# The gate's steps of each half moved and gathered, with a second buffer for expert weights

### What does this kernel compute?

```python
x = x + attention(layernorm(x), ctx, ctx)       # softmax over 128 keys, then Wo
xf = layernorm(x)
rn = layernorm(xf) * ln_gamma + ln_beta
probs = softmax(rn @ gate_w.T)                  # 8 experts
rw, sel = top_k(probs, 2)
comb = sum(one_hot(sel, 8) * rw[..., None], axis=1)
h = gelu(einsum('nc,efc->enf', xf, w1))         # every expert, exact GELU
y = einsum('enf,ecf->enc', h, w2)
x = x + einsum('enc,ne->nc', y, comb)
```

### What was edited?

In the batch loop, ScalarE copies the turned maxima of a batch between the two exponentials of the batch before it, not at the end of the loop body two batches ahead; VectorE makes the maxima before the reciprocal; TensorE turns the maxima before the next scores and, up to the last two batches, projects earlier. The first half's gate products stand ahead of the last batch's products; the gate exponential stands behind the last batch's second exponential; VectorE does the first half's logits and all three stages of weights in one go. The norm of the last two batches (`third_norm`) moves from ScalarE to VectorE, and GpSimd leaves out their scaled mean. The second half's gate steps stand in units 4 to 6 (before: 4 to 9). The second half's expert weights go into `q_res`, so that its four loads wait for no weighing, and no load waits for the one before it.

```diff
--- before.py
+++ after.py
@@ -74,7 +74,9 @@
         k_res = sb("k_res", [P, G, B, S], BF16)
         q_res = sb("q_res", [P, G, B, S], BF16)
 
-        cb = k_res[:, :, :, :].rearrange("p g b n -> p (g b n)").bitcast(F32).rearrange("p (e n) -> p e n", n=N)
+
+        cb = [r[:, :, :, :].rearrange("p g b n -> p (g b n)").bitcast(F32).rearrange("p (e n) -> p e n", n=N)
+              for r in (k_res, q_res)]
 
 
         v_z = sb("v_z", [P, LEAD + B * H * VW])
@@ -158,7 +160,7 @@
             sem(n) for n in ("rstd3_done", "lg_mm", "gate_step", "lexp_done", "comb_done"))
         w1_in, w2_in, wh_done, w1_done, w2_done = (sem(n) for n in ("w1_in", "w2_in", "wh_done", "w1_done", "w2_done"))
         cT_done, cT_sb, comb_out = sem("cT_done"), sem("cT_sb"), sem("comb_out")
-        cb_in = sem("cb_in")
+        cb_in = [sem(f"cb_in{n}") for n in range(UNITS // 2)]
         f1_done, gelu_done, hhi_done, hlo_done, f2_done, yw_done, yT_done, y_done, acc_done, filled_y = (
             sem(n) for n in ("f1_done", "gelu_done", "hhi_done", "hlo_done", "f2_done", "yw_done", "yT_done",
                              "y_done", "acc_done", "filled_y"))
@@ -237,14 +239,10 @@
                     if n == 0:
 
                         sp.wait_ge(t_done, 2 * B)
-                    after(sp, yw_done, 2 * (n - E // 2) + 2)
-
                     a = slice(2 * pair, 2 * pair + 2)
                     src = comb_d[ch:ch + 1, 2 * CB * pair:2 * CB * (pair + 1), :].rearrange("o r n -> o (r n)")
-                    sp.dma_start(cb[:, a, :].rearrange("p e n -> p (e n)"),
-                                 src.broadcast_to([P, 2 * N])).then_inc(cb_in, 16)
-                    sp.wait_ge(cb_in, 16 * (n + 1))
-
+                    sp.dma_start(cb[ch][:, a, :].rearrange("p e n -> p (e n)"),
+                                 src.broadcast_to([P, 2 * N])).then_inc(cb_in[n], 16)
 
             out_v = out.rearrange("b s d -> s b d")
             for n in range(2 * CH):
@@ -330,6 +328,10 @@
 
                 pool.wait_ge(mv2_done, b + 1)
                 w = rs2[:, :, b:b + 1]
+                if b >= B - 2:
+
+                    inv_root(w, mv2[:, b, 1:2]).then_inc(rstd2_done, 1)
+                    return
                 chained(inv_root(w, mv2[:, b, 1:2]))
                 chained(nc.gpsimd.tensor_tensor(w[:, 2, :], mv2[:, b, 0:1], consts[:, 2, 0:1], ALU.mult))
                 nc.gpsimd.tensor_tensor(w[:, 3, :], w[:, 2, :], w[:, 1, :], ALU.mult).then_inc(rstd2_done, 1)
@@ -444,17 +446,16 @@
 
             for b in range(B):
                 exps(b, 0)
+                if 2 <= b + 1 < B:
+                    rows_out(b + 1)
+                exps(b, 1)
                 if b == B - 1:
                     exp_gate(0)
-                exps(b, 1)
+                    nc.scalar.activation(warm[:, :], consts[:, 0, 0:1], ACT.Gelu).then_inc(warm_done, 1)
                 if b >= 3:
                     x_T(b - 3)
                 if b >= 2:
                     second_norm(b - 2)
-                if b + 2 < B:
-                    rows_out(b + 2)
-
-            nc.scalar.activation(warm[:, :], consts[:, 0, 0:1], ACT.Gelu).then_inc(warm_done, 1)
 
             def gelu(k):
                 u = k % 2
@@ -473,8 +474,6 @@
                 high(k)
                 if k < 3:
                     x_T(B - 3 + k)
-                if k < 2:
-                    second_norm(B - 2 + k)
                 if k == 4:
                     exp_gate(1)
                     nc.scalar.activation(warm[:, :], consts[:, 0, 0:1], ACT.Gelu).then_inc(warm_done, 1)
@@ -652,26 +651,25 @@
                 if b >= 2:
                     residual(b - 2)
                     stats_x1(b - 2)
-                if b >= 1:
-                    inverse(b - 1)
                 if b + 2 < B:
                     maxima(b + 2, 1)
                     minus(b + 2)
-                if b == B - 1:
-                    gate_logits(0)
                 if b >= 1:
+                    inverse(b - 1)
                     norm(b - 1)
-            gate_weights(0, 0)
-            gate_weights(0, 1)
-            inverse(B - 1)
+            gate_logits(0)
+            for stage in range(3):
+                gate_weights(0, stage)
             residual(B - 2)
+            comb_out_copy(0)
             stats_x1(B - 2)
-            gate_weights(0, 2)
-            norm(B - 1)
-            comb_out_copy(0)
-            residual(B - 1)
-            stats_x1(B - 1)
-
+
+            def third_norm(b):
+                dve.wait_ge(rstd2_done, b + 1)
+                dve.wait_ge(xf_done, b)
+                dve.wait_ge(xT_done, b - 1)
+                nc.vector.tensor_scalar(xf[b % 2][:, :], x_all[:, b, :], mv2[:, b, 0:1], rs2[:, 1, b:b + 1],
+                                        ALU.subtract, ALU.mult).then_inc(xf_done, 1)
 
             def low(k):
                 u, v = k % 2, k % PARTS
@@ -682,10 +680,10 @@
 
             def weigh(k):
                 u, e = k % 2, k % E
-                dve.wait_ge(cb_in, 16 * (k // 2) + 16)
+                dve.wait_ge(cb_in[k // 2], 16)
                 dve.wait_ge(f2_done, k + 1)
                 after(dve, yT_done, k - 1)
-                nc.vector.tensor_tensor(y_w[u][:, :], ps[:, 4 + u, :], cb[:, e, :], ALU.mult).then_inc(yw_done, 1)
+                nc.vector.tensor_tensor(y_w[u][:, :], ps[:, 4 + u, :], cb[k // E][:, e, :], ALU.mult).then_inc(yw_done, 1)
 
             def add_out(ch):
 
@@ -696,19 +694,31 @@
                         "p (b d) -> p b d", d=D), x_all[:, a, :], ALU.add).then_inc(acc_done, 1)
 
             low(0)
+            inverse(B - 1)
+            norm(B - 1)
+            third_norm(B - 2)
             low(1)
-            for k in range(2, UNITS):
+            residual(B - 1)
+            stats_x1(B - 1)
+            low(2)
+            third_norm(B - 1)
+            weigh(0)
+            for k in range(3, UNITS):
                 if k == UNITS - 2:
                     low(k)
                 weigh(k - 2)
-                if k == 9:
-                    comb_out_copy(1)
+                if k == 4:
+                    gate_logits(1)
+                if k == 5:
+                    gate_weights(1, 1)
                 if k != UNITS - 2:
                     low(k)
                 if k == 4:
-                    gate_logits(1)
-                if k in (5, 6, 7):
-                    gate_weights(1, k - 5)
+                    gate_weights(1, 0)
+                if k == 5:
+                    gate_weights(1, 2)
+                if k == 6:
+                    comb_out_copy(1)
                 if k == 11:
                     add_out(0)
             weigh(UNITS - 2)
@@ -904,34 +914,37 @@
                     scores(b + 2, 1)
                 if b >= 3:
                     turn_x(b - 3)
+                if b == B - 1:
+                    gate_products(0)
+                    first(0)
                 products(b, 0)
                 if b + 1 < B:
                     scores_T(b + 1, 0)
-                if b == B - 1:
-                    gate_products(0)
-                    first(0)
+                else:
+                    out_proj(b - 1)
                 products(b, 1)
+                if b + 2 < B:
+                    minus_T(b + 2)
                 if b + 3 < B:
                     scores(b + 3, 0)
-                if b + 2 < B:
-                    minus_T(b + 2)
-                if b >= 1:
+                if 1 <= b < B - 1:
                     out_proj(b - 1)
+            comb_turn(0)
+            turn_x(B - 3)
             first(1)
-            turn_x(B - 3)
-            comb_turn(0)
-            out_proj(B - 1)
             first(2)
-            turn_x(B - 2)
             for k in range(UNITS):
                 if k + 3 == UNITS - 1:
                     first(k + 3)
                 second(k)
+                if k == 0:
+                    turn_x(B - 2)
+                    out_proj(B - 1)
                 if k == 1:
                     turn_x(B - 1)
                 if k == 2:
                     gate_products(1)
-                if k == 6:
+                if k == 5:
                     comb_turn(1)
                 if k + 3 < UNITS - 1:
                     first(k + 3)
```

### Where does the old version spend its time?

One profiled execution on the slowest core, in us unless ns is written; L12 is line 12 of the kernel. 1 busy time (PEld: TensorE's weight loads), 2 busy tenths in 40 slices (PEclk: granted clock), 3 DMA queues, 4 the chain that ended last, 5 costly groups with the idle time before them and its releaser, 6 DMA issues.

```text
span 140.0 us, 2860 instructions
## 1 busy us (share of the span) xinstructions
PE 101.5 (72%) x1076; PEld 74.4 (53%) x1076; DVE 98.4 (70%) x174; ACT 69.1 (49%) x99; POOL 82.5 (59%) x120
## 2 busy tenths in 40 slices
PE   0078945216967977887987898996907998899790
PEld 0024722115745755675765676864706786687580
DVE  5597684996597998895469728945996413996721
ACT  4013431115163475567449969769820673579000
POOL 6573799999700643658707787960665241994900
PEclk9999999555699999999999999999996999999999
DMA  3799899352200000000000043440000041444102
GB/s 125 173 317 242 217 245 288 73 150 61 61 2 9 5 2 7 0 9 2 5 0 0 9 150 150 150 150 0 2 0 0 0 138 42 137 163 154 49 0 75
DMA packets 9468, 11.77 MB, mean 84 GB/s; under 512 B 1040, under 2 KB 8016, under 8 KB 9456
## 3 DMA queue, kind: packets, MB, share of 16 engines
q1 hardware_dynamic: 9216, 10.95, 26.4%
q0 software_dynamic: 240, 0.66, 1.9%
HBM read 7.84 MB, written 0.56 MB: 60 GB/s over the span
## 4 chain that ended last, share of the span: by engine, by line
PE 38%; DVE 25%; DMA 10%; ACT 10%; issue 9%; POOL 5%; DVEq 0%; ACTq 0%; SPq 0%
PE ps L875 10%; PE ps L809 8%; PE ps L859 8%; DVE h_lo L680 5%; ACT prob L411 4%; DVE mx L542 4%; DMA q_res<-q_part 4%; DMA k_res<-comb_T_dram 3%; PE ps L780 3%; DVE xn L498 3%; PE ps L768 2%; POOL rs L275 2%; DMA x_all<-in_x 2%; PE ps L883 2%; ACT h_hi L469 2%
## 5 line engine op out<-in xcount | busy, mean ns | idle before, releaser
L375 POOL TENSOR_TENSOR y_T<-y_w,y_T 128x512 f32<-128x512 f32 x14 | 27.7, 1980 | 19.1 <-DVE y_w L688 18.4
L680 DVE TENSOR_TENSOR h_lo<-rest,h_hi 128x1024 fp32r<-128x1024 f32 x16 | 21.7, 1359 | 4.9 <-ACT h_hi L469 4.9
L542 DVE TENSOR_REDUCE mx<-ps 128x8 f32<-128x1024 f32 x16 | 19.2, 1206 | 7.0 <-PE ps L768 7.0
L463 ACT ACTIVATE rest<-ps 128x1024 f32<-128x1024 f32 x16 | 16.3, 1018 | 12.9 <-PE ps L859 10.0
L688 DVE TENSOR_TENSOR y_w<-ps,k_res 128x512 f32<-128x512 f32 x16 | 11.0, 688 | 12.9 <-DMA k_res<-comb_T_dram 5.2
L411 ACT ACTIVATE prob<-ps 128x1024 f32<-128x1024 f32 x16 | 16.2, 1012 | 4.4 <-PE ps L780 4.4
L469 ACT ACTIVATE h_hi<-rest 128x1024 fp32r<-128x1024 f32 x16 | 17.0, 1061 | 0.5
L875 PE MATMUL ps<-h_hi,w_hi 128*128 128x512 f32 x32 | 13.3, 416 | 3.8 <-issue 2.4
L859 PE MATMUL ps<-xf_hi,w_lo 128*128 128x512 f32 x32 | 13.8, 431 | 0.7 <-ACT rest L463 0.7
L274 POOL TENSOR_TENSOR rs<-mv,consts 128x1 f32<-128x1 f32 (+1 forms) x10 | 2.9, 291 | 18.7 <-DVE mv L574 16.5
L859 PE MATMUL ps<-xf_hi,w_hi 128*128 128x512 f32 x32 | 13.1, 410 | 0.0
(11 more groups left out here) (106 smaller groups left out, 207.3 us busy)
## 6 DMA issues: line engine op xcount, KB each, us to landing
k_res<-comb_T_dram SPq DMA_DIRECT2D x8, 512.0 KB, 3.5
q_res<-q_part SPq DMA_DIRECT2D x10, 128.0 KB, 2.9
k_res<-k_part SPq DMA_DIRECT2D x9, 128.0 KB, 3.5
w_raw<-in_w1T SPq DMA_DIRECT2D x1, 1024.0 KB, 11.4
w_raw<-in_w2T SPq DMA_DIRECT2D x1, 1024.0 KB, 9.5
x_all<-in_x SPq DMA_DIRECT2D x2, 256.0 KB, 5.2
ctx_T<-in_ctxT SPq DMA_DIRECT2D x2, 256.0 KB, 6.5
out<-x_all SPq DMA_DIRECT2D x4, 128.0 KB, 1.9
```

The lines of the kernel that those rows point to most:

```text
L375: nc.gpsimd.tensor_tensor(y_T[:, ch, :], y_w[u][:, :], y_T[:, ch, :], ALU.add).then_inc(yT_done, 1)
L463: nc.scalar.activation(h_sb[u][:, :, :], ps[:, 2 * u:2 * u + 2, :], ACT.Gelu).then_inc(gelu_done, 1)
L542: nc.vector.tensor_reduce(mx[b % 2][:, :, h:G:2], banks, AX_X, ALU.max).then_inc(max_done, 1)
L680: nc.vector.tensor_tensor(h_lo[v][:, :, :], h_sb[u][:, :, :], h_hi[v][:, :, :], ALU.subtract)\
```

### How long did it take before?

| what | value |
|---|---|
| time, median of 3 runs | 142.8 us (141.0 to 142.89) |
| profiled execution, its time / its span | 141.85 us / 140.0 us |
| busy: PE, DVE, ACT, POOL | 101.5, 98.4, 69.1, 82.5 us |
| chain that ended last, by engine | PE 38%, DVE 25%, DMA 10%, ACT 10%, issue 9%, POOL 5% |
| `y_w` (L688): idle before it, ended by a load of expert weights | 5.2 us |
| `q_res<-q_part` loads, median from issue to landing | 2.9 us |
| `k_res<-comb_T_dram`, 512 KB each, median to landing | 3.5 us |

### Did it help?

Run time went down by 5.6%.

The kernel takes 132.72 us (132.31 to 133.07), the one before 142.17 us (141.0 to 142.89), by the medians of four executions each; the ratio is 0.9435, 95% interval 0.9389 to 0.9481. The profiled execution took 132.31 us, its span is 130.5 us.

A forecast was written before the change was run, and what follows sets the result against it. The prediction took no engine as the limit around the change, but the waits of the gate. Its terms 3.5 + 1.5 + 2.0 + 1.3 = 8.3 us took 142.8 to 134.5 us, range 130.0 to 139.5 us.

The forecast's parts named there:

- The entry into the experts: End of attention loop: gate exponential moved behind the last batch's second exponential starts GELU's table load and expert stage 3.5 us earlier.
- The logits ahead of a subtraction: Expert stage: second half's logits put ahead of a 1.71 us subtraction take 1.5 us off ScalarE's stop for two table loads.
- The turn of the weights: Expert stage: rank steps in one piece behind two subtractions cut TensorE's 4.10 us idle before the turn by about 2 us.
- A buffer of its own for the second half: Expert weights: a separate buffer removes the 5.22 us wait, which costs TensorE 1.36 us at its next matmul; counted as 1.3 us.
- Nothing for the batch loop: Batch loop: ScalarE's 0.78 us wait for turned maxima goes, but rows leave only one exponential ahead of use; no gain counted.
- The feared wait for the rows' transfer: Batch loop, strongest opposing case: transfer exposed in six batches by 1.5 us each, eating the 8.3 us and giving 143.5 us.

### Why was the prediction right in its total and wrong in its largest step?

The kernel went from 142.17 to 132.72 us by the medians, with a ratio of 0.9435; forecast were 134.5 us, in a range of 130.0 to 139.5. The main cause is the new place of the second half's gate steps. With these alone in the kernel before, the time was 133.78 us (ratio 0.9462); with these alone taken out of the kernel after, it was 140.59 us (0.9991). Their largest part is the turn of the weights on TensorE: before, TensorE idled 4.10 us ahead of it and then worked for 3.2 us at a granted clock of 0.50; after, the turn follows without an idle, and the step from the GELU of unit 8 to that of unit 9 fell from 8.49 to 2.80 us. The prediction spread its 8.3 us over four steps, and the largest of them did not hold; two others were worth more than it gave them.

**The entry into the experts, 3.5 us: wrong.** The step counted ScalarE's idle of 3.87 us before the first half's gate exponential nearly in full as time won, and the chain that ended last in the kernel before does run through that exponential. That idle falls to 1.14 us, and GELU of unit 0 starts 3.14 us earlier, of which 1.00 us is there before the entry. But from the last batch's first exponential to GELU of unit 3 it takes 17.62 us (66.01 to 83.63), and took 17.67 us before (67.01 to 84.68). With the old order of gate products and gate exponential put back into the kernel after, it took 133.05 us, where 132.72 us is without it; the interval of that ratio, 0.9321 to 0.9597, leaves no room for 3.5 us, but some for 2 us.

The trace shows two places where the lead goes. At first TensorE is the limit: it now does the gate products and the first expert matmuls ahead of the last batch's products, after waiting 1.00 us for an exponential, and from 67.07 to 81.88 us the chain that ended last stays on it without a break. From 69 to 72 us it runs at a granted clock of 0.50. Two stretches after (us, then busy time and count of PE, PEld, DVE, ACT and POOL, the granted TensorE clock, DMA share, GB/s):

```profile
66.00:69.00 3.00, 2.00 (x21) 1.83 (x21) 2.09 (x6) 2.04 (x3) 2.13 (x6) 0.94 0.00 0
69.00:72.00 3.00, 3.00 (x18) 1.93 (x21) 2.39 (x10) 2.30 (x6) 0.17 (x1) 0.50 0.00 0
```

The first expert matmuls start 0.43 us apart there instead of 0.23 us. Still, GELU of unit 2 is 2.79 us early (79.21 us against 82.00); 1.7 us of that go in the one step to unit 3. There ScalarE has to take up the turned norm of the last batch first. The row of before, then three of after:

```profile
84.35 0.28 ACT L428 ACTIVATE xf_hi<-ps 128x128 fp32r<-128x128 f32 x1 [0.25 <-PE ps L822]
```

```profile
83.30 0.28 ACT L430 ACTIVATE xf_hi<-ps 128x128 fp32r<-128x128 f32 x1 [1.97 <-PE ps L832]
...
81.36 1.25 DVE L678 TENSOR_TENSOR h_lo<-rest,h_hi 128x1024 fp32r<-128x1024 f32 x1 [1.28 <-ACT h_hi L470]
82.54 0.34 DVE L671 TENSOR_SCALAR xf<-x_all,mv,rs 128x128 f32<-128x128 f32 x1
```

ScalarE waits 1.97 us for the turn, where it waited 0.25 us; TensorE waits 1.07 us for the norm, which the change has put on VectorE behind the subtraction of unit 2. GpSimd had the norm's scale ready near 81.0 us, and VectorE sat idle for 1.28 us until 81.36. With the old order put back ScalarE waits 1.94 us at the same place, and TensorE's clock is 1.00 from 66 to 80 us, so the half clock is not what takes the lead there. A norm one place earlier was not run; what it would give is open.

The Trainium skill says in "TensorE: Matmul & The Clock Gate" (section "What's actually happening") that the clock depends on how busy TensorE has been of late. The trace of before agrees in the 3.2 us at 0.50 behind the 4.10 us of idling; after, the half-clock stretch follows busy 2.00 of 3.00 us, but busy 1.93 of 3.00 us from 80 to 83 us was followed by a clock of 1.00, so what brought the clock down at the entry stays open.

**The logits ahead of a subtraction, 1.5 us: right, a little more.** From GELU of unit 4 to that of unit 5 it was 7.12 us (86.71 to 93.83) and is 5.06 us (85.66 to 90.72), 2.06 us less. This step was not run alone; the figure is read from the two traces.

**The turn of the weights, 2.0 us: right in kind, too small.** The step from unit 8 to unit 9 fell from 8.49 to 2.80 us, while the rank steps, moved ahead, cost 1.46 us between units 5 and 8; 4.2 us are left. Two things were missed. The idle of 4.10 us has a second bill: 3.2 us at a granted clock of 0.50 cost another 1.6 us, as an estimate from eight matmuls that start 0.43 us apart instead of 0.23 us. And what stood behind the turn had no need of it: moving that one instruction a unit later in the kernel before, with VectorE's work unchanged, took 137.35 us in two of four executions, a ratio of 0.9736. The Trainium skill says in "PSUM — Partial Sum Buffer" (section "Engine vs sequencer instructions") that matmuls start and complete in program order; the trace agrees, since in that run the matmuls of unit 9 start at 101.89 us, and in the kernel before they sat behind the turn until 105.94 us.

**A buffer of its own for the second half, 1.3 us: wrong cause, the size about right.** The wait of 5.22 us for the second half's weights did go, and the lead grows by 2.43 us between units 9 and 12, of which 0.60 us go again by unit 15. But with one buffer and all waits of the loads put back into the kernel after, it took 132.1 us (ratio 0.9383). The wait goes because the weights are copied out at 98.1 us instead of 111.15; with the second half's gate moved but this copy left in unit 9, the kernel took 135.8 us, against 133.78 us with the copy moved (the two intervals overlap, so the size is loose).

**Nothing for the batch loop: near enough.** Batch 7's first exponential starts at 66.01 us instead of 67.01 us. Other traces with the new loop have it at 65.35, 65.65 and 66.33 us, two others with the old loop at 66.45 and 67.69 us, so about a microsecond may be real, but it is no larger than the spread among equal loops. The feared wait for the rows' transfer shows once, as 0.2 us ahead of a weight load of TensorE; from 40 us on the chain of after runs mainly through VectorE's maxima and TensorE. The 2.9 us that the prediction took for this transfer is the landing of 128 KB loads; the rows are 8 KB, and the profile gives no landing for them. TensorE's projections in the loop kept their place, too: only that of the batch before the last moved ahead, and that of the last batch behind unit 0's second matmuls.

That the sum came close, 8.3 us against 8.0 us by the ratio (142.17 x 0.0565), is luck, a balance of errors: too much at the entry, too little at the turn.

### What carries over to other kernels?

An instruction that waits in an in-order queue costs everything behind it that was ready: look first at what stands behind a wait, and try moving the waiting instruction one step later before making its input faster. Idle time before an instruction is worth its length only where nothing else holds the steps behind it; follow a lead for three or four units before counting it. An idle on TensorE can carry a second bill in the clock, as the 4.10 us did here, so read the granted clock of the stretch behind it.

### What was not expected of the hardware?

Idles of one length were followed by low-clock stretches of different lengths. Behind 4.10 us of idling in the kernel before, TensorE ran for 3.2 us at a granted clock of 0.50; behind 4.12 us in the kernel after with the second half's gate put back, it ran for 3.0 us at 0.50 and 3.0 us more at 0.56. Behind the 1.58 us of idling in the kernel after the clock stayed at 1.00. Why the two stretches differ is open.

On ScalarE a change of table cost little beyond the load itself here. After the change the stop at the second gate exponential holds two loads of 1.28 us, an activation of 0.23 us and one of 0.20 us, and lasts 2.96 us in all (87.76 to 90.72). The Trainium skill gives in "ScalarE: Activation LUTs" (section "What ACT_TABLE_LOAD costs") 1,283 ns for the load, which the trace bears out, and 1,380 ns of draining on top, which it does not: by that figure two switches alone would be 5.3 us, as an estimate, and the measurement decides.
